# Two attentions read the unnormed input; mean and deviation move into weights and behind the product

## The diff under test

Weights for queries, keys and values of both attentions are multiplied once by `I - 1/C` (TensorE, then a copy back by ScalarE), ahead of the norms of L1, and the scale of the queries by GpSimd is left out. The unnormed input is turned and projected. `rstd` is spread over all partitions by a transpose and copied by ScalarE with the factor `HD ** -0.25` (HD is 16), so that queries and keys each carry half of the usual scale; VectorE multiplies queries and keys by it as it takes them out of PSUM, half by half; values are scaled by `rstd` in ScalarE's copy, half by half. Heads 4 and 5 are projected and scaled later, behind the first scores, and their values go to four strips, with `w_proj`'s rows repeated. The sign operations of the feed-forward weights stand behind the first attention on ScalarE. The fillers ahead of the turns in L1 are fewer, and the attentions, which no longer call `turn`, have none there. Left out below: semaphore and tile declarations, and moved calls of one line.

```diff
-NORM_WAIT = {L0B: 3, L1A: 5, L1M: 6, L1B: 5, A2: 3, F2: 0, A3: 4, MO: 5}
+NORM_WAIT = {L0B: 3, L1A: 2, L1M: 6, L1B: 2, A2: 3, F2: 0, A3: 4, MO: 5}
...
-    "l1": {"n1_g": 1, "n1_b": 1, "mix": HALVES * TOK, "on_g": 2, "on_b": 2, "w_out": 2 * C,
+    "l1": {"centre": C, "n1_g": 1, "n1_b": 1, "mix": HALVES * TOK, "on_g": 2, "on_b": 2, "w_out": 2 * C,
...
-        Q_BANK, K_BANK, QK_BANK, V_BANK = range(4)
+        HALF_BANKS, QK_BANK, V_BANK = (0, 1), 2, 3
+        RAW_TURN, CENTRE_BANKS = 2, (7, 6)
+        R_SPOTS = ((3, half(0)), (2, half(2)))
         SCORE_BANKS = PROBS_TURN = (4, 5, 6, 7, 0, 1)
         AV_BANK, REC_BANK, PROJ_BANK = 2, 7, 4
         EARLY_RESIDUAL = (3, 4)
+        SCALED_BEHIND, VALUES_BEFORE = 1, 2
...
+            def centre_weights(a):
+                pe.wait_ge(pack_loaded[("l2", "l3")[a]], 16)
+                pe.wait_ge(pack_loaded["l1"], 16)
+                mm(psum[0:C, CENTRE_BANKS[a], 0:QKV_W], part("l1", "centre", C), w_qkv[a], start=True, stop=True
+                   ).then_inc(centre_filled, 1)
...
+            centre_weights(0)
             turn(L1A)
+            pe.wait_ge(w_centred, 1)
...
+            pe.wait_ge(moments_ready, HALVES * (L1M + 1))
+            centre_weights(1)
             turn(L1B, (MLP_DOWN, UP_CONV))
+            pe.wait_ge(w_centred, 2)
...
             def attention(a, l):
-                masks(0)
-                turn(l)
-                pe.wait_ge(wq_scaled, a + 1)
                 w, n = w_qkv[a], UNITS[0][1] * STRIP
                 nb = UNITS[1][1] * STRIP
-                new_rows = ((Q_BANK, slice(0, n), qa_filled), (K_BANK, slice(n, 2 * n), ka_filled),
-                            (QK_BANK, slice(2 * n, 2 * n + 2 * nb), qkb_filled))
-                def queries_keys(k, t):
-                    bank, cols, filled = new_rows[k]
-                    signalled(mm(psum[:, bank, half(t)], w[:, cols], normed_t[:, half(t)], start=True, stop=True), t, filled)
-                by_halves(l, range(2), queries_keys, (2,))
+                def turn_raw(t):
+                    pe.wait_ge(x_updated, HALVES * ((UP_F2 if a else UP_L1) - 1) + t + 1)
+                    if t:
+                        turned(0, l)
+                    nc.tensor.transpose(psum[0:C, RAW_TURN, half(t)], X[:, t, :], ident).then_inc(turn_filled, 1)
+                def spread_r(t):
+                    pe.wait_ge(rstd_ready, HALVES * l + t + 1)
+                    if t:
+                        turned(1, l)
+                    bank, cols = R_SPOTS[t]
+                    nc.tensor.transpose(psum[:, bank, cols], rstd[:, l, t:t + 1].broadcast_to([P, P]), ident
+                                        ).then_inc(r_filled, 1)
+                def queries_keys(t):
+                    turned(t, l)
+                    for j in range(2):
+                        ins = mm(psum[:, HALF_BANKS[t], half(j)], w[:, n * j:n * j + n], raw_t[:, half(t)],
+                                 start=True, stop=True)
+                    ins.then_inc(qk_filled, 1)
+                def queries_keys_b():
+                    pe.wait_ge(r_copied, HALVES * (a + 1))
+                    ins = mm(psum[:, QK_BANK, 0:TOK], w[:, 2 * n:2 * n + 2 * nb], raw_t[:, :], start=True, stop=True)
+                    ins.then_inc(qkb_filled, 1)
                 def new_values():
                     for t in range(HALVES):
-                        ins = mm(psum[:, V_BANK, C * t:C * t + C], normed_t[:, half(t)], w[:, QKV_W - C:QKV_W],
+                        ins = mm(psum[:, V_BANK, C * t:C * t + C], raw_t[:, half(t)], w[:, QKV_W - C:QKV_W],
                                  start=True, stop=True)
                     ins.then_inc(v_filled, 1)
-                def scores(u):
+                def scores(u, part_of):
                     h0, n = UNITS[u]
-                    for cols, moving in ((slice(0, P), slice(0, P)), (slice(P, BLOCKS), slice(0, TOK))):
-                        for h in range(h0, h0 + n):
-                            rows = slice(STRIP * (h - h0), STRIP * (h - h0) + STRIP)
-                            ins = mm(psum[:, SCORE_BANKS[h], cols], q_t[rows, u, half(cols.start // P)],
-                                     k_t[rows, u, moving], start=False, stop=(cols.start > 0))
-                            if cols.start:
-                                ins.then_inc(scores_filled, 1)
+                    cols, moving = ((slice(0, P), slice(0, P)), (slice(P, BLOCKS), slice(0, TOK)))[part_of]
+                    for h in range(h0, h0 + n):
+                        rows = slice(STRIP * (h - h0), STRIP * (h - h0) + STRIP)
+                        ins = mm(psum[:, SCORE_BANKS[h], cols], qk_t[rows, u, 0, half(part_of)],
+                                 qk_t[rows, u, 1, moving], start=False, stop=(part_of > 0))
+                        if part_of:
+                            ins.then_inc(scores_filled, 1)
+                masks(0, 2)
+                turn_raw(0)
+                masks(2, UNITS[0][1])
+                if a:
+                    turn_raw(1)
+                    queries_keys(0)
+                    spread_r(0)
+                else:
+                    spread_r(0)
+                    turn_raw(1)
+                    queries_keys(0)
+                spread_r(1)
+                queries_keys(1)
...
-                            last = k == 1 and h0 + r >= NH - UNITS[0][1]
-                            ins = mm(psum[STRIP * r:STRIP * r + STRIP, AV_BANK, TOK - width:TOK], v_sb[:, k, h0 + r, :],
-                                     probs_t[:, h0 + r, TOK * k:TOK * k + width], start=not (k or u), stop=last)
+                            rows = STRIP * (r + (n * k if u else 0))
+                            ins = mm(psum[rows:rows + STRIP, AV_BANK, TOK - width:TOK], v_sb[:, k, h0 + r, :],
...
-                for u in range(len(UNITS)):
-                    pe.wait_ge(q_ready, 2 * a + u + 1)
-                    pe.wait_ge(k_ready, 2 * a + u + 1)
-                    if u:
-                        masks(1)
-                    scores(u)
-                    if not u:
-                        new_values()
+                for t in range(HALVES):
+                    pe.wait_ge(qk_ready, HALVES * a + t + 1)
+                    scores(0, t)
+                new_values()
+                queries_keys_b()
+                masks(UNITS[0][1], NH)
+                pe.wait_ge(qkb_ready, 2 * (a + 1))
+                for t in range(HALVES):
+                    scores(1, t)
...
-            keep_warm(6, 4)
+            keep_warm(5, 4)
...
+            def centred_weights(a):
+                act.wait_ge(centre_filled, a + 1)
+                nc.scalar.activation(w_qkv[a], psum[0:C, CENTRE_BANKS[a], 0:QKV_W], ACT.Copy).then_inc(w_centred, 1)
...
             def attention_act(a, l):
                 load_table(ACT.Exp)
-                turned_half(l)
-                act.wait_ge(ka_filled, a + 1)
-                nc.scalar.activation(k_t[:, 0, :], psum[:, K_BANK, 0:TOK], ACT.Copy).then_inc(k_ready, 1)
-                act.wait_ge(qkb_filled, a + 1)
-                n = UNITS[1][1] * STRIP
-                nc.scalar.activation(k_t[0:n, 1, :], psum[n:2 * n, QK_BANK, 0:TOK], ACT.Copy).then_inc(k_ready, 1)
+                act.wait_ge(turn_filled, turn_no(l, 0))
+                nc.scalar.activation(raw_t[:, half(0)], psum[0:C, RAW_TURN, half(0)], ACT.Copy).then_inc(turned_act, 1)
+                for t, (bank, cols) in enumerate(R_SPOTS):
+                    act.wait_ge(r_filled, HALVES * a + t + 1)
+                    nc.scalar.activation(r_wide[:, half(t)], psum[:, bank, cols], ACT.Copy, scale=HD ** -0.25
+                                         ).then_inc(r_copied, 1)
                 def copy_probs(h):
                     act.wait_ge(probs_turned, NH * a + h + 1)
                     nc.scalar.activation(probs_t[:, h, :], psum[:, PROBS_TURN[h], 0:BLOCKS], ACT.Copy).then_inc(probs_act, 1)
+                def copy_values(t):
+                    act.wait_ge(v_filled, a + 1)
+                    act.wait_ge(v_zero, 1)
+                    for u, (h0, n) in enumerate(UNITS):
+                        ins = nc.scalar.activation(v_sb[:, t, h0:h0 + n, HD * u:HD * u + HD], fresh[:, t, h0:h0 + n, :],
+                                                   ACT.Copy, scale=rstd[:, l, t:t + 1])
+                    ins.then_inc(v_ready, 1)
+                fresh = psum[:, V_BANK, 0:HALVES * C].rearrange("p (t h d) -> p t h d", t=HALVES, h=NH)
                 for h in range(NH):
+                    if h == VALUES_BEFORE:
+                        copy_values(0)
                     act.wait_ge(nmax_ready, NH * a + h + 1)
                     for t, cols in enumerate(QUERY_COLS):
                         ins = nc.scalar.activation(probs[:, h, cols], psum[:, SCORE_BANKS[h], cols], ACT.Exp,
                                                    bias=nmax[:, t, h:h + 1], accum_out=prob_sums[:, t, h:h + 1])
```

(128 more changed lines are left out.)

## The program it belongs to

```python
def _ln_t(v, eps=1e-05):
    m = jnp.mean(v, axis=-1, keepdims=True)
    s = jnp.var(v, axis=-1, keepdims=True)
    return (v - m) / jnp.sqrt(s + eps)
...
    t = t + _L2_attn_ref(_ln_t(t), L2_attn_w_attn, L2_attn_w_proj)
    t = t + _L2_ffn_ref(_ln_t(t), L2_ffn_W1, L2_ffn_b1, L2_ffn_W2, L2_ffn_b2)
    t = t + _L3_attn_ref(_ln_t(t), L3_attn_W_qkv, L3_attn_W_proj, L3_attn_b_proj)
    t = t + _L3_ffn_ref(_ln_t(t), L3_ffn_gate_w, L3_ffn_gate_b, L3_ffn_w1, L3_ffn_b1, L3_ffn_w2, L3_ffn_b2)
...
# one attention, of the normed input x:
    qkv = x @ w_attn
    q, k, v = jnp.split(qkv, 3, axis=-1)
    ...
    att = jnp.einsum('bqhd,bkhd->bhqk', q, k) * scale
    att = jnp.where(causal[None, None], att, jnp.finfo(att.dtype).min)
    att = jax.nn.softmax(att, axis=-1)
    out = jnp.einsum('bhqk,bkhd->bqhd', att, v).reshape(b, t, c)
    return out @ w_proj
```

## Baseline

| | before |
|---|---|
| time, median of 3 | 99.54 us (99.54 to 100.17) |
| profiled execution | 99.74 us, span 98.0 us on the slowest core |
| busy: TensorE, VectorE, ScalarE, GpSimd | 87.2, 58.5, 41.1, 27.0 us |
| granted clock, mean of the cores | 0.983 to 1.0 |
| chain that ended last, by engine | TensorE 61%, VectorE 13%, ScalarE 11%, GpSimd 3% |
| its largest lines | exponentials (L826) 10%, filler products (L331) 4%, projection (L543) 3%, values (L578) 3%, `rstd` (L1223) 3% |
| one turning of a normed half (L341) | 310 ns on TensorE, mean of 14 records |
| copy of a turned half on VectorE (L893) | 0.29 us |

### Profiler output for the unedited kernel

The page is one execution under the profiler, slowest core; times in us unless marked ns, Lnnn a source line. Parts: engine busy times, 40 slices in busy tenths (PEclk is TensorE's granted clock), DMA queues, the critical chain, the costliest instruction groups (busy, mean ns, idle before and its releaser), DMA issues.

```text
span 98.0 us, 1741 instructions; the slowest of 8 cores (97.3 to 98.0 us)
## 1 busy us (share of the span) xinstructions
PE 87.2 (89%) x621; PEld 61.6 (63%) x621; DVE 58.5 (60%) x202; ACT 41.1 (42%) x123; POOL 27.0 (28%) x58
## 2 busy tenths in 40 slices
PE   5939999999899997999979889799997988999990
PEld 2338464687589875947546656453663643998990
DVE  3419794585655487473994457757479637652141
ACT  4226154033420111863795710750349962456500
POOL 7404799341930353040010030004200204240000
PEclk9995899999999999999999999999999999999999
DMA  1799999983000000000000000000000000000001
GB/s 43 107 272 247 269 390 386 328 281 155 0 3 0 7 0 0 3 0 0 0 0 10 0 0 0 0 0 0 0 0 7 0 0 3 0 0 0 7 0 40
DMA packets 2052, 6.27 MB, mean 64 GB/s; under 512 B 490, under 2 KB 755, under 8 KB 1915
## 3 DMA queue, kind: packets, MB, share of 16 engines
q1 hardware_dynamic: 2025, 6.15, 20.9%
q10 hardware_dynamic: 18, 0.01, 0.0%
HBM read 6.05 MB, written 0.10 MB: 63 GB/s over the span
## 4 chain that ended last, share of the span: by engine, by line
PE 61%; DVE 13%; ACT 11%; DMA 5%; POOL 3%; issue 3%; SPq 0%; POOLq 0%; DVEq 0%
ACT probs L826 10%; PE psum L691 6%; DMA pack_dft_sb<-pack_dft 5%; PE psum L331 4%; PE psum L682 4%; PE psum L493 4%; PE psum L374 3%; POOL rstd L1223 3%; PE psum L578 3%; PE psum L543 3%; DVE normed L880 3%; PE psum L341 3%; PE psum L382 3%; DVE stats L869 2%; PE psum L559 2%
## 5 line engine op out<-in xcount | busy, mean ns | idle before, releaser
L1223 POOL TENSOR_TENSOR rstd<-moments,exponent 128x1 f32<-128x1 f32 x18 | 9.9, 564 | 34.5 <-DVE moments L872 29.0
L331 PE MATMUL psum<-warm 128*64 128x512 bf16 x58 | 17.3, 423 | 1.0 <-POOL warm L1233 1.0
L826 ACT ACTIVATE probs<-psum,nmax 128x128 f32<-128x128 f32 (+1 forms) x24 | 9.7, 444 | 2.6 <-DVE nmax L1081 2.6
L331 PEld LDWEIGHTS psum<-warm 128*64 128x64 bf16 x58 | 6.0, 120 | 7.6 <-issue 3.1
L569 PE MATMUL psum<-ident,probs 128*128 128x128 f32 x36 | 6.6, 291 | 1.6 <-ACT probs L826 1.2
L1081 DVE TENSOR_REDUCE nmax<-psum 128x1 f32<-128x128 f32 (+1 forms) x24 | 6.5, 346 | 1.2 <-PE psum L559 1.2
L737 ACT ACT_TABLE_LOAD x5 | 6.4, 1283 | 1.4 <-PEq L1412 1.4
L854 ACT ACTIVATE hidden<-psum,pack_l_sb 128x256 f32<-128x256 f32 x12 | 5.2, 471 | 3.5 <-PE psum L682 2.0
L569 PEld LDWEIGHTS psum<-ident,probs 128*128 128x128 f32 x36 | 3.7, 140 | 4.4 <-ACT probs L826 4.0
L341 PE MATMUL psum<-ident,normed 128*96 128x128 f32 x14 | 4.3, 310 | 1.9 <-DVE normed L880 1.6
L691 PE MATMUL psum<-pack_l_sb,hidden 128*128 128x96 f32 x48 | 6.0, 275 | 0.0
(11 more groups left out here) (195 smaller groups left out, 174.1 us busy)
## 6 DMA issues: line engine op xcount, KB each, us to landing
pack_l_sb<-pack_l SPq DMA_DIRECT2D x1, 1754.0 KB, 17.7
pack_l_sb<-pack_l SPq DMA_DIRECT2D x1, 789.5 KB, 11.6
pack_w_sb<-pack_w SPq DMA_DIRECT2D x3, 234.0 KB
pack_l_sb<-pack_l SPq DMA_DIRECT2D x1, 674.5 KB, 13.4
pack_w_sb<-pack_w SPq DMA_DIRECT2D x1, 468.0 KB
pack_l_sb<-pack_l SPq DMA_DIRECT2D x1, 385.0 KB, 9.0
pack_m_sb<-pack_m SPq DMA_DIRECT2D x1, 337.5 KB, 9.7
pack_dft_sb<-pack_dft SPq DMA_DIRECT2D x1, 295.0 KB, 5.3
```

What stands on the lines that cost most here:

```text
L331: mm(psum[0:WARM, bank, :], warm[:, :], warm[:, :].unsqueeze(1).broadcast_to([P, 512 // WARM, WARM]), start=True, stop=True)
L826: ins = nc.scalar.activation(probs[:, h, cols], psum[:, SCORE_BANKS[h], cols], ACT.Exp, bias=nmax[:, t, h:h + 1], accum_out=prob_sums[:, t ...
L1223: nc.gpsimd.tensor_tensor(rstd[:, l, t:t + 1], moments[:, l, t, 1:2], exponent[:, t:t + 1], ALU.pow).then_inc(rstd_ready, 1)
```

## Timing with the edit

The kernel now needs 1.6% less time.

The changed kernel takes 98.08 us (97.95 to 98.69, 4 runs) where the kernel before, timed beside it, takes 99.86: a ratio of 0.9835, 95% interval 0.9804 to 0.9866, so 1.65% faster. A second set of runs on a chip of its own gave 0.9861 (0.9824 to 0.9899). Some executions come out over 1 us longer because of a single core; ratios leave them out, and of such a profiled execution another core or a later stretch is read.

What follows compares the result with a forecast made beforehand. Around both attentions it took latency as the bound: one chain of hand-overs between VectorE, TensorE, ScalarE and GpSimd. Terms -1.0 - 1.3 + 1.2 - 0.8 = -1.9 us, taken as -1.7, gave 97.8 us, range 96.9 to 99.1.

Steps and rivals of the forecast that it cites:

- the unnormed input in both attentions: Input to first maximum: normalized input leaves the chain of waits, gaining 1.0 us in the first attention, 1.3 in the second.
- which pieces leave the chain in the second attention: Second attention: normalized input, second half's deviation wait and heads 4, 5 product leave; 3.2 us replaces 4.52.
- how much the third head's maxima are held up: Softmax: behind two 0.42 us multiplies and their product, the third maximum comes some 0.6 us after ScalarE could use it.
- what four strips save: End of each attention: values of heads 4, 5 on four strips instead of two, about 0.4 us less, twice.
- the second block of scores: First attention, last product before the first maximum: counted at 0.45 us within the 2.9 us.
- the second half's wait for the reciprocal deviation: Before the first maximum: this wait was to leave the chain; no size of its own, part of the 1.0 and 1.3.
- both spreading transposes and both of their copies: Second attention: the two scale transposes and their copies stand in line ahead of the second half, within the 3.2 us.
- What goes back in the softmax: First to last exponential: VectorE's multiplies delay the third maximum, value copies hide in the gap; costs 0.6 us, twice.
- the wait for their product: Softmax: VectorE, after the multiplies, waits for the product of heads 4, 5; counted within the 0.6 us.
- the halving: Last values of heads 4, 5: four strips run side by side, taking about 0.4 us off 0.80.
- The way to the other side: Both attentions: softmax stretches 1.3 us each and the clock falls once, giving 100.2 us; no separate chance given.
- VectorE falling behind and the clock falling: Attentions: VectorE lags the stretched maxima, values wait for its copies; fewer fillers let the granted clock fall once; 100.2 us.

## Review

### Why the prediction was right, and where its sizes were off

**The whole.** It gave 97.8 us, 1.7 us faster; 98.08 was measured, 1.8 us under the kernel before timed beside it. The main cause is the unnormed input in both attentions: with the input normalized again and all else left as changed, the kernel ran at 0.9973 of the time before instead of 0.9835 to 0.9861, and the two attentions together took 1.57 us longer. The prediction had this cause; three of its steps failed in part: which pieces leave the chain in the second attention, how much the third head's maxima are held up, and what four strips save.

**The time to the first maximum.** The prediction took the normalized input out of the chain of waits and put 1.0 and 1.3 us on it. From the input in SBUF to the first maximum, the marks it counted between, the first attention takes 3.11 us instead of 3.90 (0.79 less; its input also lands 0.08 us sooner behind the last down product, which makes 0.87), the second 3.29 instead of 4.52 (1.23 less). The size was near, a little high in the first. One term in it was too small: the second block of scores was put at 0.45 us and takes 0.75, as it has 256 of the 384 columns, for which both blocks together took 0.94 before.

Its account of the second attention was wrong in two points. It said that the second half's wait for the reciprocal deviation leaves the chain. It stayed. TensorE has the transpose that spreads the deviation ahead of the projection of the second half, and waits there until 67.90 us, though the turned half was ready at 67.41. And it had both spreading transposes and both of their copies in line; only the second transpose is in the chain, for the last copy was over at 68.54 us, before the products at 68.69. The gain lies behind the deviation: from its end to the first maximum it was 3.33 us (68.65 to 71.98 in the chain before) and is 2.15 us (67.86 to 70.01). The subtract-and-scale (0.34 us) and the copy of the turned half are gone from there, and the transpose that spreads the deviation, 0.32 us, stands where the turn of the same length stood. Of the 1.23 us, 0.25 belongs to the order by halves with heads 4 and 5 behind, as it is gained with the input normalized too. That a product which needs nothing from the deviation waits with it agrees with the Trainium skill, "PSUM — Partial Sum Buffer", section "Engine vs sequencer instructions", by which matrix products start and complete in program order.

**What the prediction left out.** The change also moves two sign operations on ScalarE from ahead of the first attention to behind it, and the sum has no term for that. With them put back ahead of the first attention, the first maximum came 0.51 us later, most of the 0.57 us that the unnormed input brings in that attention; up to the scaled output that attention then takes 12.77 us, nearly the 12.81 of the normalized input. The unnormed input pays in the first attention only together with that move. The reason is the load of the exponential's table: before the change the first turned half came at 43.44 us and the load, ended at 42.85, stood in nobody's way; the unnormed half is turned at 42.32, and the load has to be over by then. It takes 1.28 us in every trace here. The Trainium skill, "ScalarE: Activation LUTs", section "What ACT_TABLE_LOAD costs", has 1283 ns for it, which agrees, and a drain of about 1380 ns with it, which these traces don't show, and the measurement decides here: in the changed kernel the last Gelu record ends at 40.78, the load runs from 40.80 to 42.08, and the next record starts at 42.09.

**What goes back in the softmax.** Predicted 0.6 us in each attention, measured 0.37 (4.97 to 5.34 us from first to last exponential). The mechanism was the one named: VectorE's two multiplies for heads 4 and 5 hold up the third head's maxima, and the value copies hide in the gap. With the copies taken out of it the exponentials still took 5.35 us. What failed is the wait for their product, which the prediction counted in: the product was ready 1.05 us behind the start of the maxima, right when VectorE had done two heads (1.15 us), so that VectorE hardly waited for it.

**The four strips.** Predicted 0.4 us in each attention, measured 0.19: the last values take 0.61 instead of 0.80 us, and 0.80 again when put back on two strips. The step that failed is the halving. The two blocks that now run side by side are not equal, 256 and 128 columns; the longer one is left, an estimate of 0.80 x 256/384 = 0.53 us from that row, and 0.61 was measured.

**Why it came out.** The gain of the strips was put twice too high (0.8 for 0.38 us) and the price of the softmax by more than half (1.2 for 0.74), and the two errors nearly cancel; that is luck, and the sum is closer than its terms: -2.10 + 0.74 - 0.38 = -1.74 us in the chain, against -2.3 + 1.2 - 0.8 = -1.9. The order by halves with heads 4 and 5 behind gained 0.3 us (4.75 to 4.43) and 0.25 us (6.09 to 5.84) up to the first maximum, and the strips 0.38 us in all; the softmax took 0.74 us back. With the input normalized, all the rest of the change is worth 0.17 us.

**The way to the other side.** The prediction named VectorE falling behind and the clock falling. In the changed kernel VectorE did not fall behind, and a mean clock of 0.982 or less on one core came in three of eight executions, as one of 0.983 did in the profiled execution before; the one of the three that was traced has its fall at 12 to 15 us, not in an attention. Both came with the value copies put behind the exponentials and VectorE's multiplies one head later: VectorE's copies of the turned probabilities then held the values, with the attention 0.3 us longer (12.54 us; 12.55 with the value copies alone put behind), and the granted clock was 0.50 for 2 us at least on one core, which took 0.66 us more for the attention. Not tried: a changed kernel with heads 4 and 5 projected ahead of the first scores, and one with the projection of the second half ahead of the spread of its deviation.

### What to carry to other kernels

A per-token factor that commutes with a product can be multiplied in behind it, and a mean can go into the weights; that pays where the normalization stands on a chain of short hand-overs, and what it pays is the instructions that stood behind the late factor, not the wait for it. When a stage starts earlier, look at what was idle there before, a table load or a copy on another engine: it now has to be earlier too. Before moving a piece of work out of a gap, see whether a second cause ends in the same gap.

### What the hardware showed that was not expected

With the value copies behind the exponentials and VectorE's multiplies one head later, TensorE's granted clock fell to 0.50 (1.2 of 2.4 GHz) on one core behind an idle gap of 1.13 us. It did not fall in the gap: TensorE had been busy for 0.27 us of the 1.00 from 47 to 48 us, at a clock of 1.00, and was busy for all of the next, in which the clock began to fall (0.73 on average). It came back at about 52 us. The 12 transposes of that stretch took 2.82 us instead of 1.53. The other seven cores had the same gap and kept 1.00 there.
